# Both ends and the order of steps 1 to 4 of a transformer block's kernel

**Profile.** The page is one execution under the profiler, slowest core; times in us unless marked ns, Lnnn a source line. Parts: engine busy times, 40 slices in busy tenths (PEclk is TensorE's granted clock), DMA queues, the critical chain, the costliest instruction groups (busy, mean ns, idle before and its releaser), DMA issues.

```text
span 195.0 us, 8989 instructions; the slowest of 8 cores (190.1 to 195.0 us)
## 1 busy us (share of the span) xinstructions
PE 170.6 (87%) x3952; PEld 138.1 (71%) x3952; DVE 137.4 (70%) x306; ACT 114.5 (59%) x245; POOL 112.8 (58%) x137
## 2 busy tenths in 40 slices
PE   7879996888789788899898879989998999998980
PEld 6779874667668666678676658867877878885670
DVE  0003777558346679688999869996997896999782
ACT  3012754745596678896676466846956966662120
POOL 8200355730222127685585758999987985963921
PEclk9979999999999999999999999999999999999997
DMA  7859930000000160121200182314341003010002
GB/s 154 238 164 277 314 138 3 5 5 0 3 0 3 40 125 7 54 67 49 57 3 7 32 246 63 87 34 129 78 151 35 3 7 87 5 32 5 3 3 61
DMA packets 7061, 13.54 MB, mean 69 GB/s; under 512 B 1256, under 2 KB 2800, under 8 KB 7024
## 3 DMA queue, kind: packets, MB, share of 16 engines
q1 hardware_dynamic: 6592, 12.09, 22.1%
q10 hardware_dynamic: 432, 0.88, 1.8%
HBM read 12.67 MB, written 0.30 MB: 67 GB/s over the span
## 4 chain that ended last, share of the span: by engine, by line
PE 55%; DVE 13%; POOL 9%; DMA 8%; issue 7%; ACT 4%; ACTq 1%; DVEq 0%; POOLq 0%
PE proj L324 23%; PE scb L468 6%; POOL maxdiag L1256 5%; DMA xpix<-in_pixels 5%; PE valb L500 4%; PE scb L456 4%; PE mxb L445 3%; DVE rowmax L963 3%; PE valb L488 3%; PE proj L396 3%; DMA gate_all<-gate_dram 3%; DVE rsum L976 2%; PE valb L324 2%; POOL h L1233 2%; ACT VP L765 2%
## 5 line engine op out<-in xcount | busy, mean ns | idle before, releaser
L1256 POOL TENSOR_TENSOR maxdiag<-rowmax,ct 128x288 bf16<-128x288 f32 x72 | 47.7, 683 | 53.3 <-DVE rowmax L963 52.9
L963 DVE TENSOR_REDUCE rowmax<-mxb 128x8 f32<-128x288 f32 x72 | 29.5, 452 | 14.4 <-PE mxb L445 14.0
L976 DVE RECIPROCAL rsum<-valb 128x144 f32<-128x144 f32 x35 | 36.7, 1050 | 3.4 <-PE valb L488 3.1
L774 ACT ACTIVATE probs<-scb 128x576 f32<-128x576 f32 x36 | 23.5, 652 | 26.2 <-PE scb L468 26.1
L324 PE MATMUL proj<-x_hi,w_hi 128*128 128x288 f32 x84 | 27.5, 328 | 3.0 <-DVE gated L1012 0.9
L1247 POOL TENSOR_TENSOR w_lo<-wx,w_hi 128x512 fp32r<-128x512 f32 x21 | 26.5, 1278 | 0.0
L954 DVE TENSOR_SCALAR KM<-kf,ct 128x288 bf16<-128x288 f32 x36 | 23.6, 695 | 4.1 <-ACT kf L712 3.2
L324 PE MATMUL proj<-x_lo,w_hi 128*128 128x288 f32 x84 | 24.8, 295 | 0.0
L468 PE MATMUL scb<-QM,kf 32*36 32x72 f32 x1152 | 24.6, 222 | 0.1
L324 PE MATMUL proj<-x_hi,w_lo 128*128 128x288 f32 x84 | 24.6, 293 | 0.0
L324 PEld LDWEIGHTS proj<-x_hi,w_hi 128*128 128x128 f32 x84 | 15.7, 187 | 9.1 <-issue 4.0
(11 more groups left out here) (164 smaller groups left out, 315.1 us busy)
## 6 DMA issues: line engine op xcount, KB each, us to landing
wx<-in_wqkv SPq DMA_DIRECT2D x15, 256.0 KB, 3.1
wx<-in_wqkv SPq DMA_DIRECT2D x3, 768.0 KB, 10.7
wo<-in_wout SPq DMA_DIRECT2D x8, 256.0 KB, 4.3
gate_all<-gate_dram SPq DMA_DIRECT2D x8, 144.0 KB, 3.5
w<-in_w_attn SPq DMA_DIRECT2D x2, 512.0 KB, 5.5
xpix<-in_pixels ACTq DMA_DIRECT2D x1, 432.0 KB, 9.5
tokw<-in_tok_W SPq DMA_DIRECT2D x1, 384.0 KB, 7.5
ct<-in_table SPq DMA_DIRECT2D x1, 375.0 KB, 9.4
```

Source lines behind the costliest of these rows:

```text
L774: act_f(probs[:, k % 2].rearrange("p c h t -> p c (h t)"), scb[:, :, 0:NH * T], ACT.Exp, scale=HD ** -0.5)\
L963: v.tensor_reduce(rowmax[:, k % 2, c], mxb[:, c, 0:NH * T].rearrange("p (h t) -> p h t", t=T), AX, ALU.max)\
L976: v.reciprocal(rsum[:, k % 2], (bank[2] if at_end else valb[k % 2])[:, HT:2 * HT]).then_inc(S["rsum_ready"], 1)
L1256: g_.tensor_tensor(maxdiag[:, k % 2, c], rowmax[:, k % 2, c].unsqueeze(2).to_broadcast([P, NH, T]), const("negdiag").unsqueeze(1).to_broad ...
```

**Old kernel.**

- time, median of 3 runs: 197.05 us (194.44 to 197.35)
- profiled execution: 197.1 us; its spans 190.1 to 195.0 us over the cores, the slowest core 5
- busy on core 5: PE 87%, DVE 70%, ACT 59%, POOL 58%
- granted clock of core 5: 0.986
- the chain that ended last: PE 55%, DVE 13%, POOL 9%, DMA 8%, issue 7%, ACT 4%

**Reference program.**

```python
h = patches(x) @ tok_W.T + tok_b                        # 64 images x 36 tokens x 256
h = h + attention(layernorm(h), w_qkv, w_out, b_out)    # 16 heads of 16, rope
x = layernorm(h)
r = relu(layernorm(x @ rW1.T + rb1) * ln_g + ln_b)
probs = softmax(r @ rW2.T + rb2)                        # 8 experts
gates = top_2(probs) / sum(top_2(probs))                # 0 for the other six
for e in range(8):                                      # every expert on every token
    q, k, v = (x @ W[e].T + b[e] for W, b in ((qW, qb), (kW, kb), (vW, vb)))
    o = softmax(q @ k.T / 4) @ v                        # 16 heads of 16, over the 36 tokens of an image
    h = h + gates[e] * (o @ oW[e].T + ob[e])
```

**Modification.** Landing: the second token half's matmuls of the second group go ahead of the third group's wait. Step 0's pairs 1 to 3 and all of step 8: TensorE subtracts the maxima with `rowmax` itself, broadcast, as the weights and a fixed negative diagonal as the data, before any diagonals are made by GpSimd. The norm ahead of step 1, the value projections of steps 1 and 2 and the router's row are put in another order. Evictions: the output of expert 2 (step 2) goes to ScalarE with its product on VectorE later, those of steps 6 and 7 to ScalarE with products on GpSimd, into space that the pixels had; GpSimd makes the KM masks of step 4. The last output's parts have banks of their own. New semaphores `second_gated` and `held_gated` are left out below.

```diff
same_slot = sb("same_slot", [P, P], BF16)
+        own_row = sb("own_row", [P, T], BF16)
         mean_d = sb("mean_d", [P, P])
...
         VP = sb("VP", [P, 2, OWN, NH, HD, 2])
-        rowmax = sb("rowmax", [P, 2, 2, NH])
+        rowmax = sb("rowmax", [P, 2, 2, NH], BF16)
         maxdiag = sb("maxdiag", [P, 2, 2, NH, T], BF16)
...
         first_out = sq
+        held = xpix.rearrange("p (b c) n -> p b c n", c=KC)
+        second_out = xpix[:, 0:KC]
...
         block = ctx.enter_context(nc.Block())
-        NTILES = 4
+        NTILES = 5
         LAST = STEPS - 1
...
+        straight = lambda s, p: s == LAST or (s == 0 and p > 0)
+        diagonals = lambda k: 2 * sum(not straight(j // PAIRS, j % PAIRS) for j in range(k))
         half = lambda u: slice(u * HALF, (u + 1) * HALF)
...
+        LAST_BANKS = (0, 1, 3)
...
                 for m in range(KC):
-                    last = product(proj[k % 2][:, m * n:(m + 1) * n],
+                    last = product(bank[LAST_BANKS[k]][:, m * n:(m + 1) * n],
                                    [(wo[:, (LAST - 1) % WO, c, chunk(m)], OT[:, LAST % 2, c, LAST_PARTS[k]]) for c in range(KC)])
...
                     wait(("exp_done", k))
+                if straight(s, p):
+                    for c in range(2):
+                        wait(("max_ready", 2 * k + c + 1))
+                        for n in range(NH):
+                            for j in range(2):
+                                mm(scb[positions(j), c, n * T:(n + 1) * T], rowmax[slot(j), k % 2, c, n:n + 1].to_broadcast([SLOT, T]),
+                                   own_row[slot(j)], start=(n == 0), stop=False)
+                    return
                 for c in range(2):
-                    wait(("maxdiag_ready", 2 * k + c + 1))
+                    wait(("maxdiag_ready", diagonals(k) + c + 1))
                     mm(scb[:, c, 0:NH * T], same_slot[:], maxdiag[:, k % 2, c].rearrange("p h t -> p (h t)"), start=True, stop=False)
...
                     wait(v_free(s, p // 2))
+                if (s, p) == (2, 0):
+                    wait(("r_normed", 1))
                 if k >= 2:
...
                     late_maxima = s < 2 and p + 1 == PAIRS // 2
-                    subtract_maxima(s, p)
+                    ends = s in (0, LAST)
+                    if not ends:
+                        subtract_maxima(s, p)
                     if p + 1 < PAIRS and not late_maxima:
...
                         maxima(s + 1, 0)
+                    if (s, p) == (1, 0):
+                        replicate(1, 1)
+                    if ends:
+                        subtract_maxima(s, p)
                     scores(s, p)
...
                             lambda: project_qk(2, 0, 0, ("q_prep", 4)), lambda: project_qk(2, 0, 1, ("k_kept", 2))],
-                        1: [router_mean, lambda: project_qk(2, 1, 0, ("q_prep", 5)), lambda: project_qk(2, 1, 1, ("k_kept", 3)),
-                            lambda: project_v(1, 1, ("k_kept", 4))],
-                        2: [lambda: project_v(2, 0, ("q_prep", 6))],
-                        3: [lambda: project_v(2, 1, v_free(1, 1)), lambda: turn_v(2, 0), lambda: turn_v(2, 1)],
+                        1: [router_mean, lambda: project_qk(2, 1, 0, ("q_prep", 5)), lambda: project_qk(2, 1, 1, ("k_kept", 3))],
+                        2: [lambda: turn_v(1, 1), lambda: project_v(2, 0, ("q_prep", 6))],
+                        3: [lambda: turn_v(2, 0), lambda: turn_v(2, 1)],
                     }
...
                 free_0 = ("out_read", (s - 3) * UNITS + 1) if s > 2 else v_free(s, 0)
-                free_1 = ("out_read", (s - 3) * UNITS + 2) if s > 2 else ("r_normed", 1)
+                free_1 = ("out_read", (s - 3) * UNITS + 2) if s > 2 else v_free(s, 1)
                 at = {
...
-                wait(("rdiag_ready", 1), v_free(2, 1))
-                mm(bank[1][:, 0:TOK], ones[:], rdiag[:].rearrange("k t n -> k (t n)"), start=True, stop=True).then_inc(S["rrep_done"], 1)
+                wait(("rdiag_ready", 1), ("o_ready", 2 * PAIRS - 1))
+                mm(valb[0][:, 0:TOK], ones[:], rdiag[:].rearrange("k t n -> k (t n)"), start=True, stop=True).then_inc(S["rrep_done"], 1)
...
                 pe.wait_ge(tok_loaded[k], 32)
-                for u in range(UNITS if k == 0 else 1):
+                for u in range(UNITS if hi < FC else 1):
                     for m in range(KC):
...
                 if hi < FC:
-                    keep_warm(bank[3], 5 if k == 0 else 4)
-            lo, hi = TOK_GROUPS[1]
+                    keep_warm(bank[3], 5 if k == 0 else 8)
             add_patches(1, 0, lo, hi)
             mean(0, 0)
-            add_patches(1, 0, hi, FC)
             add_patches(1, 1, lo, hi)
             variance(0, 0)
-            add_patches(1, 1, hi, FC)
...
-            wait(("h_ready", KC + 1))
+            mean(0, 1)
             replicate(0, 0)
-            mean(0, 1)
             keep_warm(bank[7], 1)
...
             project_v(1, 0, ("q_prep", UNITS + 1))
+            variance(1, 1)
             turn_v(1, 0, ("k_kept", 1))
-            variance(1, 1)
             for s in range(1, STEPS):
...
                 if s == 1:
-                    early[0] = [lambda: replicate(1, 1)]
-                    early[2] = [router_variance, lambda: turn_v(1, 1), lambda: wait(("rvar_kept", 1))]
+                    early[2] = [lambda: project_v(1, 1, ("k_kept", 4)), router_variance, lambda: wait(("rvar_kept", 1))]
+                    early[3] = [lambda: project_v(2, 1, v_free(1, 1))]
                 elif s < LAST:
...
                 if s == 2:
-                    late[0].insert(1, router_replicate)
+                    late[0].append(router_replicate)
                     late[2] = [late[2][0], router_logits, lambda: project_v(3, 1, ("gstep", 1))]
...
             project_last_out(1, ("out_read", (LAST - 1) * UNITS))
-            project_last_out(2, ("half_kept", 1))
+            project_last_out(2)
...
+            def keep_second_out(g):
...
+                act.wait_ge(S["out_done"], 2 * UNITS + g + 1)
+                act_f(second_out[:, g], proj[g][:, 0:TOK], ACT.Identity, bias=obias[:, 1, g:g + 1], scale=1.0).then_inc(S["out_read"], 1)
...
+            def hold_out(s, g):
...
+                act.wait_ge(S["out_done"], s * UNITS + g + 1)
+                act_f(held[:, s - LAST + 2, g], proj[g][:, 0:TOK], ACT.Identity, bias=obias[:, s - 1, g:g + 1], scale=1.0)\
+                    .then_inc(S["out_read"], 1)
...
                     work[0] += [lambda: keep_first_out(0), lambda: keep_first_out(1)]
+                if s == 4:
+                    work[0] += [lambda: keep_second_out(0), lambda: keep_second_out(1)]
                 if s == 2:
...
             keep_patches(1, 0)
+            keep_patches(1, 1)
             root(0, 0)
-            keep_patches(1, 1)
             square(0, 1)
...
             last.then_inc(S["q_prep"], 1)
+            square(1, 1)
             keep_vt(1, 0)
-            square(1, 1)
-            copy_v(1, 0, (0,))
             root(1, 1)
             load_table(ACT.Exp)
+            copy_v(1, 0, (0,))
             attend(1, {
...
                 2: [lambda: copy_v(1, 1), lambda: keep_vt(2, 0), lambda: split_w(3, 0)],
-                3: [lambda: split_w(3, 1), lambda: keep_vt(2, 1), lambda: split_w(3, 2), lambda: copy_v(2, 0), lambda: copy_v(2, 1)],
+                3: [lambda: keep_vt(2, 1), lambda: split_w(3, 1), lambda: split_w(3, 2), lambda: copy_v(2, 0), lambda: copy_v(2, 1)],
             })
-            for s in range(2, STEPS):
+            for s in range(2, LAST):
                 attend(s, work_of(s))
...
-            act.wait_ge(S["out_added"], LAST * UNITS)
+            hold_out(LAST - 2, 0)
+            hold_out(LAST - 2, 1)
+            attend(LAST, {1: [lambda: hold_out(LAST - 1, 0)], 2: [lambda: hold_out(LAST - 1, 1)]})
...
             for m in range(KC):
-                last = act_f(gated[:, m, half(0)], proj[0][:, m * HALF:(m + 1) * HALF], ACT.Identity,
+                last = act_f(held[:, 2, m, half(0)], proj[0][:, m * HALF:(m + 1) * HALF], ACT.Identity,
                              bias=obias[:, LAST - 1, m:m + 1], scale=1.0)
...
             dve.wait_ge(S["table_loaded"], 16)
+            v.tensor_copy(own_row[:], const("negdiag")).then_inc(S["tiles_ready"], 1)
             v.tensor_copy(same_slot[:], const("same_slot")).then_inc(S["tiles_ready"], 1)
...
                 if k >= 2:
-                    dve.wait_ge(S["maxdiag_ready"], 2 * (k - 1))
+                    dve.wait_ge(*((S["score_done"], k - 1) if straight((k - 2) // PAIRS, (k - 2) % PAIRS) else
+                                  (S["maxdiag_ready"], diagonals(k - 1))))
                 dve.wait_ge(S["max_mm"], k + 1)
...
+            def gate_second():
...
+                dve.wait_ge(gate_loaded[1], 16)
+                for g in range(KC):
+                    dve.wait_ge(S["out_read"], UNITS + g + 1)
```

(58 more changed lines are left out.)

**Estimate beforehand.** TensorE was taken to bound the middle, with gains mostly elsewhere. Terms 0.6 + 1.7 + 1.0 + 1.2 - 0.2 + 1.6 = 5.9 us, less 0.6 us given back, made 5.3 us: 191.7 us, range 188.8 to 194.6.

**After the run.** The kernel now needs 1.8% more time.

The kernel after took 199.69 us (median of 4 runs, 198.44 to 201.13) against 196.56 us for the kernel before (4 runs): a ratio of 1.018, 95% interval 1.013 to 1.024. It is slower, where 191.7 us was forecast; whether by more than 2% stays open. The profiled execution took 198.4 us, with spans of 192.2 to 196.6 us over the cores.

The account below looks back on a forecast made before the run.

Parts of the forecast that it names:

- the last step's price: Last step: a 0.6 us wait on maxdiag goes, small matmuls cost 0.2 us more a pair; net loss 0.2 us.
- Slower by extra work on GpSimd and 1 us a pair: Small subtractions take 1 us a pair, GpSimd's work delays maxima and last adds: over 7 us, 198.5 us; chance 0.04.
- Step 0, 1.7 us expected from direct subtraction: Step 0, pairs 1 to 3: waits on GpSimd's maxdiag go, until ScalarE's exp, copies and splits take over; 1.7 us gained.
- Landing, 0.6 us expected: Pixel landing: eight matmul records move into idle time before it; the norm's chain lets perhaps 0.6 us through.
- Second norm and order, 1.0 + 1.2 us expected: Second norm: project_qk(1, 1) starts earlier, 1.0 us; steps 1 to 4: waits on VP copies and router's scale partly go, 1.2 us.
- Tail, 1.6 us expected: Tail: the output's second and third part, with banks of their own, follow the third pair's values directly, 1.6 us earlier.
- The terms of the rest, 3.8 us by my sum: Landing, second norm, steps 1 to 4 and tail, less 0.6 us given back by extra ScalarE and GpSimd work: 3.8 us.

**Why the prediction was wrong.**

The main cause: in the last step TensorE ran out of instructions. The direct subtraction adds 60 TensorE instructions to a pair, few long matmuls are left there to cover them, and TensorE then runs through a block of 256 instructions in 2.1 us, while two blocks were never requested under 3.24 us apart. It stood still for 3.7 to 4.4 us in that step, was granted 1.2 GHz instead of 2.4 GHz behind a hole on seven of eight cores, and the step's first to last exponential went from 8.2 to 13.9 us. With the direct subtraction taken out of the last step alone the change took 194.6 us, 0.8% faster than the kernel before; with the direct subtraction alone in the kernel before, 202.0 us, 2.2% slower; with 64 small matmuls of a constant put into each pair of that kernel's last step, 203.7 us, 3.9% slower, again with holes at block ends. The next block ended in a hole too (0.8 to 2.2 us), though it held 3.25 us of work at the full clock: its request came 2.6 to 3.7 us after the last block end, where half of all come after 0.6 to 1.6 us. Why it was late stays open.

- **The step that failed: the last step's price.** I said that 32 small matmuls for two long ones cost 0.2 us a pair and that, one wait on GpSimd's diagonals gained, the step loses 0.2 us. By its work that was right: the pair's subtraction takes 0.50 us, where it took 0.28 us, and on the core whose clock stayed full the step grew by 4.2 us, which is its holes. Measured, the step lost 5.7 us (median): 4.3 us of holes, 1.05 us for four matmuls at the half clock on core 6, and a rest of some 0.4 us, other work at that clock among it. I priced the instructions by the time in which they run and put the time in which they have to be brought at nothing. The profile before had the sign: TensorE had 31 instruction packets of 16 KB, most of its few waits on "issue" stood in the middle of groups of small matmuls, and 2.7 us of holes at block ends were there already (1.4 to 3.4 us over the cores).
- **Slower by extra work on GpSimd and 1 us a pair** was how I had the other side come out. The side was right, the mechanism was not: with all evictions and products moved but no direct subtraction the kernel took 194.0 us, 1.1% faster than before.
- **Step 0, 1.7 us expected from direct subtraction.** The wait on the diagonals went, but the pairs' exponentials only closed from 8.2 to 7.9 us. Holes took at most a part: there was one of 0.4 to 1.1 us at a block end, but with direct subtraction alone in the kernel before, four cores had no hole to speak of in step 0 and still took 7.6 to 7.7 us. The third pair's exponential stands behind ScalarE's copies and weight split in both kernels, as I had said it would, but I left 1.7 us where this leaves about 0.6 us. On core 6 of the kernel after the scores end at 33.5 us and the exponential follows ScalarE's split; on core 6 of the kernel before, in the last two rows, it does the same:

```profile
32.15 1.63 ACT L783 ACTIVATE VP<-proj 36x256 f32<-36x256 f32 x4 [1.09 <-PE proj L404]
32.79 0.71 PE L484 MATMUL scb<-QM,kf 32*36 32x72 f32 x32
33.80 0.63 ACT L763 ACTIVATE w_hi<-wx 128x512 fp32r<-128x512 f32 x1
34.45 0.65 ACT L792 ACTIVATE probs<-scb 128x576 f32<-128x576 f32 x1
...
33.38 0.63 ACT L745 ACTIVATE w_hi<-wx 128x512 fp32r<-128x512 f32 x1
34.03 0.65 ACT L774 ACTIVATE probs<-scb 128x576 f32<-128x576 f32 x1
```

- **Landing, 0.6 us expected.** From the last pixel group's first matmul to the first exponential it fell from 17.2 to 16.8 us. But that first matmul started at 11.6 us, not 11.1 us (medians over the cores), behind eight warming matmuls with no idle time left, and the first exponential stands at 28.5 us as before. The gain was spent on work put into the gap.
- **Second norm and order, 1.0 + 1.2 us expected.** Up to step 2 they came to what I had for both: 0.4 us from the last exponential of step 0 to the first of step 1, 1.3 us in step 1, 0.5 us in step 2. Steps 3 to 7 then gave back 1.9 us (81.4 to 83.3 us from the first exponential of step 3 to the first of step 8), and without direct subtraction nothing (81.3 us). Most of it is one block's hole of 0.9 to 3.2 us in step 3 (17.2 us without direct subtraction, where blocks end elsewhere in the program, against 19.0 us with it). Step 4 took 17.7 us without direct subtraction too, against 15.7 us before, so its loss belongs to the rest of the change; steps 5 to 7 took 1.5 us less than before in that run. Of step 4's loss 1.0 us shows in the trace, on every core of the kernel after and of the one without direct subtraction: VectorE's product for the output of expert 2, which the change put there, stands ahead of the masks of step 5, and the rough scores wait for these (core 6 of the kernel after). No run took that product out, and the rest of the loss stays open.

```profile
118.07 1.72 DVE L1055 TENSOR_TENSOR gated<-xpix,gate_all 128x288 f32<-128x288 f32 x2
119.71 1.58 DVE L988 TENSOR_SCALAR KM<-kf,ct 128x288 bf16<-128x288 f32 x2
121.40 0.32 PE L453 MATMUL mxb<-KM,QB 32*64 32x72 bf16 x16 [0.73 <-issue]
```

- **Tail, 1.6 us expected,** 1.6 us measured: 9.8 to 8.2 us from the last exponential to the end.

The terms of the rest, 3.8 us by my sum without the two of direct subtraction, came to 2.2 us (0.7 to 3.8). Of the 8.0 us between forecast and measurement the last step has 5.5 us; the others are mostly steps 3 to 7, step 0 and the landing.

**What to carry to other kernels.**

A small instruction has two prices, its run time and its place in the instruction stream; where 256 instructions of an engine run in less time than their block needs to come, the second decides. On TensorE here two requests were never under 3.24 us apart, 13 ns an instruction, and with a late request a block took 4.9 to 6.4 us in step 8. Blocks with 3.6 to 3.9 us of work passed without a hole where requests came in time. Before long matmuls are traded for many short ones, count weight loads and matmuls over the densest few microseconds, and read waits on "issue" in the middle of a group as missing instructions; at the head of a group they can be waits for data, as three were here. Where blocks end matters as well: 96 instructions more, far ahead, took the kernel after from 199.7 to 196.7 us.

**What the runs showed of the hardware that was not expected.**

- A packet of TensorE's instructions took 0.88 to 2.1 us to move (median 1.0), but its first instruction began, in the holes over 0.35 us, 0.9 to 1.65 us after it had landed. Only a part of the price is the transfer.
- The request for a block sometimes comes late: 5.0 to 7.4 us after the last block end in step 3 on all eight cores of the kernel after, where half of all come after 0.6 to 1.6 us. The hole there reaches 3.2 us. In step 8 it came 2.6 to 3.7 us after, ahead of the second large hole. Nothing in these runs says why the request waits.
- One-element matmuls are no cheap filler: 32 of them (128 x 1 by 1) took 0.87 us, 27 ns each, and 64 of 64 x 36 by 36, put on alternate halves of the array, took 0.90 us, 14 ns each, where no hole cut them.
- The granted clock fell to half behind a single hole of 2 us on core 6, in a stretch that was otherwise full, over the 2.9 us behind it. It did not fall behind every such hole: core 6's of 1.9 us in the pair before and core 0's of 2.2 and 1.6 us were followed by none.
